# A transformer layer's opening: both halves of x first in 4 KB pieces, then conditioning, then weights; warming on a set tile; VectorE's opening list reordered

## The diff under test

SyncE issues both halves of x first and then the vectors, the identity, both halves of `ada1_w`, the mask, and the weight halves with sin and cos. The host lays x out so that a partition's two rows of a half lie together, 4 KB in one piece; the reads of x elsewhere follow that layout. `warm` now reads a tile that VectorE sets as its first instruction, in place of the identity and `ada1_w`; six such matmuls stand at the head of TensorE's list, one between the transposes, and four on the identity before the second conditioning half. All four x tiles are transposed ahead of the first conditioning half. VectorE makes the statistics of x first, makes the mask after the first gains, and makes the low parts of wq and wk later in its list; ScalarE makes the high parts of wq and wk one step later; GpSimd sets `pick` after the four `rstd1`, and makes wv's low part only after h is split.

```diff
--- before.py
+++ after.py
@@ -199,6 +199,7 @@
         row_in = [sem(f"row_in{i}") for i in range(2)]
         w_in = {(w, i): sem(f"{w}_in{i}") for w in ("wq", "wk", "wv") for i in range(2)} | {("wo", 0): sem("wo_in")}
         w_hi_done, w_lo_done = sem("w_hi_done"), sem("w_lo_done")
+        warm_set = sem("warm_set")
         const_set, cond_set, bq_scaled = sem("const_set"), sem("cond_set"), sem("bq_scaled")
         ada_done, ada_copied, ada_t_done = sem("ada_done"), sem("ada_copied"), sem("ada_t_done")
         ada_sum_done, gain_done, scaled_bias_done, norm_ready = sem("ada_sum_done"), sem("gain_done"), sem("scaled_bias_done"), sem("norm_ready")
@@ -501,10 +502,9 @@
 
             def warm(count):
 
-                pe.wait_ge(ident_in, 16)
-                pe.wait_ge(ada_in[0][0], 16)
+                pe.wait_ge(warm_set, 1)
                 for _ in range(count):
-                    nc.tensor.matmul(dense[0], ident[:], ada[0][:, 0, 0, :], start=True, stop=True)
+                    nc.tensor.matmul(dense[0][:, 0:HALF], h32_start[:, 0, 0:P], h32_start[:, 0, 0:HALF], start=True, stop=True)
 
 
             def transpose_norm2(b, t):
@@ -520,21 +520,24 @@
                 last.then_inc(tr2_done, 1)
 
 
+            def warm_ident(count):
+
+                pe.wait_ge(ident_in, 16)
+                for _ in range(count):
+                    nc.tensor.matmul(dense[0][:, 0:P], ident[:], ident[:], start=True, stop=True)
+
             def start():
+                warm(6)
                 transpose_start(0)
                 transpose_start(1)
+                warm(1)
+                transpose_start(2)
+                transpose_start(3)
                 conditioned(0, 0)
-                warm(1)
                 transpose_conditioned(0, 0)
-                transpose_start(2)
-                warm(1)
-                transpose_start(3)
-                warm(1)
-                warm(1)
+                warm_ident(4)
                 conditioned(0, 1)
                 transpose_conditioned(0, 1)
-                warm(1)
-                warm(1)
                 project(0, 0, 0, 0, range(0, 1))
                 project(0, 0, 1, 0, range(0, 1))
                 project(0, 0, 0, 0, range(1, 2))
@@ -1094,7 +1097,7 @@
             def load_ln(b, t):
 
                 act.wait_ge(tr_done, TT * b + t - 1)
-                act.dma_start(x_ln[:, t % 2, :], dram["x"][b, t * P:(t + 1) * P, :]).then_inc(ln_in[t % 2], 16)
+                act.dma_start(x_ln[:, t % 2, :], dram["x"][b, t // 2, :, t % 2, :]).then_inc(ln_in[t % 2], 16)
 
             def load_w1(col):
 
@@ -1122,13 +1125,13 @@
 
             def start():
                 copy_conditioned(0, 0)
-                weight_half_hi('wq', 0)
                 norm_start(0)
                 norm_start(1)
                 copy_conditioned(0, 1)
-                weight_half_hi('wk', 0)
+                weight_half_hi('wq', 0)
                 norm_start(2)
                 norm_start(3)
+                weight_half_hi('wk', 0)
                 weight_half_hi('wv', 0)
                 raw_qk(0, 0, 0)
                 raw_qk(0, 0, 1)
@@ -1604,29 +1607,30 @@
 
 
             def start():
+                nc.vector.memset(h32_start[:, 0, :], 1.0).then_inc(warm_set, 1)
                 nc.vector.memset(cond[:], 0.0).then_inc(cond_set, 1)
+                norm_stats(0, 0)
+                norm_stats(0, 1)
+                normed(0, 0)
+                norm_stats(0, 2)
+                normed(0, 1)
+                norm_stats(0, 3)
                 dve.wait_ge(vecs_in, 16)
                 dve.wait_ge(cond_set, 1)
                 nc.vector.tensor_copy(cond[:, :, 0:B], vecs[:, VECS['cond']].rearrange('p (c b) -> p c b', b=B)).then_inc(cond_set, 1)
                 nc.vector.tensor_scalar(vecs[:, VECS['bq']], vecs[:, VECS['bq']], SCALE, None, ALU.mult).then_inc(bq_scaled, 1)
-                norm_stats(0, 0)
-                norm_stats(0, 1)
-                normed(0, 0)
-                dve.wait_ge(mask_in, 16)
-                nc.vector.tensor_scalar(mask[:], mask8[:], 1.0, -MASKED, ALU.subtract, ALU.mult).then_inc(mask_set, 1)
-                normed(0, 1)
-                norm_stats(0, 2)
-                norm_stats(0, 3)
                 normed(0, 2)
                 normed(0, 3)
                 norm_params(0, 0)
+                dve.wait_ge(mask_in, 16)
+                nc.vector.tensor_scalar(mask[:], mask8[:], 1.0, -MASKED, ALU.subtract, ALU.mult).then_inc(mask_set, 1)
+                split_start(0)
+                norm_params(0, 1)
+                split_start(1)
                 weight_lo('wq')
-                split_start(0)
-                split_start(1)
-                norm_params(0, 1)
-                weight_lo('wk')
                 split_start(2)
                 split_start(3)
+                weight_lo('wk')
                 norm_stats(1, 0)
                 norm_stats(1, 1)
                 rotate(0, 0)
@@ -1965,7 +1969,6 @@
 
             def start():
                 pool.memset(eps[:], EPS).then_inc(const_set, 1)
-                set_pick()
                 pool.memset(half_power[:], -0.5).then_inc(const_set, 1)
                 pool.memset(f32(ones[:]), 1.0).then_inc(const_set, 1)
                 pool.wait_ge(const_set, 3)
@@ -1973,6 +1976,8 @@
                 rstd1(0, 1)
                 rstd1(0, 2)
                 rstd1(0, 3)
+                set_pick()
+                pool.wait_ge(h_lo_done, KC)
                 weight_half_lo('wv', 0)
                 rstd1(1, 0)
                 rstd1(1, 1)
@@ -2158,17 +2163,15 @@
 
             def load_ln(b, t):
                 sp.wait_ge(tr_done, TT * (b - 1) + t + 3)
-                sp.dma_start(x_ln[:, t % 2, :], dram["x"][b, t * P:(t + 1) * P, :]).then_inc(ln_in[t % 2], 16)
+                sp.dma_start(x_ln[:, t % 2, :], dram["x"][b, t // 2, :, t % 2, :]).then_inc(ln_in[t % 2], 16)
 
             def load_res(b):
                 sp.wait_ge(second_done, TILES * (UNITS - 1))
-                sp.dma_start(x_res[b][:], dram["x"][b].rearrange("(t p) n -> p t n", p=P)).then_inc(res_in, 16)
-
-            x0 = dram["x"][0].rearrange("(t p) n -> p t n", p=P)
+                sp.dma_start(x_res[b][:].rearrange("p (a t) n -> p a t n", a=2), dram["x"][b].rearrange("a p t n -> p a t n")).then_inc(res_in, 16)
 
             def load_first(t):
 
-                sp.dma_start(x_res[0][:, t:t + 2, :], x0[:, t:t + 2, :]).then_inc(x_in[t // 2], 16)
+                sp.dma_start(x_res[0][:, t:t + 2, :], dram["x"][0, t // 2]).then_inc(x_in[t // 2], 16)
 
             def load_half(name, half):
                 load_weight(name, slice(half * HALF, (half + 1) * HALF), w_in[name, half])
@@ -2202,23 +2205,23 @@
 
 
             def start():
+                load_first(0)
+                load_first(2)
                 load(vecs, 'vecs', vecs_in)
                 load(ident, 'ident', ident_in)
+                load_ada(0, 0)
+                load_ada(0, 1)
                 load(mask8, 'mask', mask_in)
-                load_first(0)
-                load_ada(0, 0)
-                load_first(2)
                 load_half('wq', 0)
-                load_ada(0, 1)
-                put_mask()
                 load_half('wk', 0)
                 load(sin, 'sin', consts_in)
+                load(cos, 'cos', consts_in)
+                load_half('wv', 0)
+                put_mask()
                 load_ln(1, 0)
-                load_half('wv', 0)
+                load_ln(1, 1)
                 ones_rows(1)
-                load_ln(1, 1)
                 first_mask_row()
-                load(cos, 'cos', consts_in)
                 load_half('wq', 1)
                 ones_rows(0)
                 load_half('wk', 1)
@@ -2376,7 +2379,8 @@
     in_maps = []
     for core in range(CORES):
         own = slice(core * B, (core + 1) * B)
-        arrays = shared | {"x": given["x"][own], "mask": mask[own], "vecs": packed_vectors(given, given["cond"][own])}
+        x = np.ascontiguousarray(given["x"][own].reshape(B, 2, 2, P, H).transpose(0, 1, 3, 2, 4))
+        arrays = shared | {"x": x, "mask": mask[own], "vecs": packed_vectors(given, given["cond"][own])}
         in_maps.append({f"in_{name}": a for name, a in arrays.items()})
 
     nc = bacc.Bacc("TRN2", target_bir_lowering=False, num_devices=1, dynamic_dma_scratch_size=64)
```

## The program it belongs to

```python
h = _ada_norm(x, cond, ln1_g, ln1_b, ada1_w, ada1_b)   # shift, scale = split(cond @ w + bw); LN(x) * (1 + scale) + shift
q, k, v = h @ wq + bq, h @ wk + bk, h @ wv + bv        # split into heads
q, k = _apply_rotary(q, sin, cos), _apply_rotary(k, sin, cos)
scores = q @ k.T / sqrt(HD);  scores = where(attn_mask, scores, -inf)
x = x + softmax(scores) @ v @ wo + bo
h = _ada_norm(x, cond, ln2_g, ln2_b, ada2_w, ada2_b)
x = x + gelu(h @ ff_w1 + ff_b1) @ ff_w2 + ff_b2
```

## Where the time went without the edit

| | before |
|---|---|
| time, median of 3 executions | 413.08 us (412.09 to 413.57) |
| span of the profiled execution, slowest core (core 4) | 410.2 us |
| spans of the 8 cores | 405.6 to 410.2 us |
| TensorE (PE) busy | 390.2 us, 95% |
| VectorE (DVE), ScalarE (ACT), GpSimd (POOL) busy | 59%, 59%, 35% |
| share of the chain that ended last | PE 84%, DVE 6%, DMA 3%, issue 2% |

### Profiler output for the unedited kernel

One profiled execution on the slowest core, in us unless ns is written; L12 is line 12 of the kernel. 1 busy time (PEld: TensorE's weight loads), 2 busy tenths in 40 slices (PEclk: granted clock), 3 DMA queues, 4 the chain that ended last, 5 costly groups with the idle time before them and its releaser, 6 DMA issues.

```text
span 410.2 us, 5836 instructions; the slowest of 8 cores (405.6 to 410.2 us)
## 1 busy us (share of the span) xinstructions
PE 390.2 (95%) x1960; PEld 291.2 (71%) x1960; DVE 243.3 (59%) x461; ACT 241.4 (59%) x527; POOL 141.8 (35%) x144
## 2 busy tenths in 40 slices
PE   1989979989999999999999999999999999999996
PEld 1568568645687657676554888888888888888885
DVE  3698978997988888878889574662301311111013
ACT  1355868898999999899976384574442122222220
POOL 3133975563779185830654400030314000000000
PEclk9999989998999999999999999999999999999999
DMA  7997555343251525264634580000000110000002
GB/s 204 304 298 241 146 138 118 82 112 83 62 123 41 141 66 119 50 136 130 185 127 141 194 245 12 0 0 2 1 2 0 42 62 0 0 2 0 0 2 103
DMA packets 21290, 38.08 MB, mean 93 GB/s; under 512 B 3960, under 2 KB 7546, under 8 KB 20428
## 3 DMA queue, kind: packets, MB, share of 16 engines
q1 hardware_dynamic: 18060, 31.41, 28.8%
q10 hardware_dynamic: 3200, 6.29, 4.7%
HBM read 23.50 MB, written 2.17 MB: 63 GB/s over the span
## 4 chain that ended last, share of the span: by engine, by line
PE 84%; DVE 6%; DMA 3%; issue 2%; POOL 1%; SPq 1%; ACT 1%; ACTq 0%; DVEq 0%; POOLq 0%
PE banks L970 21%; PE banks L977 21%; PE banks L380 9%; PE banks L456 7%; PE banks L472 6%; PE banks L487 6%; PE banks L404 5%; PE banks L392 5%; DMA x_res<-in_x 2%; DVE h_b L1586 1%; DVE h_t_lo L1404 1%; DMA q_stack<-q_stack 1%; PE banks L357 1%; PE banks L507 1%; POOL h_t_lo L1932 1%
## 5 line engine op out<-in xcount | busy, mean ns | idle before, releaser
L1474 DVE TENSOR_REDUCE neg_max<-banks 128x1 f32<-128x512 f32 x128 | 83.6, 682 | 17.4 <-PE banks L456 16.5
L1829 DVE TENSOR_TENSOR act_t_lo<-act,act_t_hi 128x512 fp32r<-128x512 f32 x32 | 22.6, 705 | 113.8 <-ACT act_t_hi L1319 113.8
L1065 ACT ACTIVATE banks<-banks,neg_max 128x512 f32<-128x512 f32 x128 | 85.2, 668 | 6.3 <-DVE neg_max L1474 5.8
L1058 ACT ACTIVATE probs<-banks 128x512 f32<-128x512 f32 x128 | 71.1, 601 | 14.4 <-PE banks L472 12.2
L1311 ACT ACTIVATE act<-banks,vecs 128x512 f32<-128x512 f32 x32 | 22.0, 688 | 97.7 <-PE banks L970 93.1
L456 PE MATMUL banks<-k_stack,q_stack 97*128 97x512 f32 x128 | 49.4, 417 | 3.4 <-issue 2.4
L970 PE MATMUL banks<-h_t_hi,w_hi 128*128 128x512 f32 x128 | 50.3, 393 | 0.5 <-POOL h_t_lo L1932 0.5
L970 PE MATMUL banks<-h_t_hi,w_lo 128*128 128x512 f32 x128 | 49.9, 390 | 0.0
L970 PE MATMUL banks<-h_t_lo,w_hi 128*128 128x512 f32 x128 | 49.8, 389 | 0.0
L977 PE MATMUL banks<-w_hi,act_t_lo 128*128 128x512 f32 x128 | 49.8, 389 | 0.0
L977 PE MATMUL banks<-w_hi,act_t_hi 128*128 128x512 f32 x128 | 49.8, 389 | 0.0
(11 more groups left out here) (147 smaller groups left out, 708.5 us busy)
## 6 DMA issues: line engine op xcount, KB each, us to landing
ada<-in_ada_w SPq DMA_DIRECT2D x4, 1024.0 KB, 11.2
w<-in_ff_w ACTq DMA_DIRECT2D x4, 1024.0 KB, 6.8
o<-recip_scratch SPq DMA_DIRECT2D x32, 64.0 KB, 2.1
w<-in_ff_w SPq DMA_DIRECT2D x2, 1024.0 KB, 8.5
out<-x_res SPq DMA_DIRECT2D x8, 256.0 KB, 2.1
q_stack<-part_hi SPq DMA_DIRECT2D x28, 64.0 KB, 2.0
k_stack<-part_hi SPq DMA_DIRECT2D x28, 64.0 KB, 2.0
q_stack<-q_stack SPq DMA_DIRECT2D x7, 256.0 KB, 3.1
```

Source lines behind the costliest of these rows:

```text
L1058: nc.scalar.activation(probs(u, s)[:, hh, :], second_bank(u, i)[0][:], ACT.Exp).then_inc(exp_done, 1)
L1065: nc.scalar.activation(first[i % 3][:], first[i % 3][:], ACT.Exp, bias=neg_max[:, half, i:i + 1], accum_out=sums[:, half, i:i + 1]).then_i ...
L1474: nc.vector.tensor_reduce(neg_max[:, half, i:i + 1], first[i % 3][:], AX_X, ALU.max, negate=True).then_inc(max_done, 1)
L1829: nc.vector.tensor_tensor(act_t[1][:, j % RING, :], act32[:, j % 2, :], f32(act_t[0][:, j % RING, :]), ALU.subtract).then_inc(act_lo_done, 1)
```

## Expected

It took TensorE as the bound: first projections ending at 27.7 us against about 29.0 gain 1.3 us, most of it kept and a small part lost, giving 411.9 us, in the range 409.5 to 414.5.

## Timing with the edit

The edit cost 0.96% of the run time.

| | before | after |
|---|---|---|
| time, median (lowest to highest) of 6 executions each | 412.32 us (411.28 to 413.57) | 416.39 us (415.07 to 417.71) |
| ratio to before | 1 | 1.0096, 95% interval 1.007 to 1.0123 |
| spans of the 8 cores, profiled execution | 405.6 to 410.2 us | 410.9 to 414.8 us |

The account below looks back on a forecast made before the run.

Parts of the forecast that it names:

- a gain in the opening of 1.3 us: First projections: twenty-one matmuls after wk's low part end at 27.7 us against about 29.0; chance 0.47 for a faster kernel.
- the strongest way to the other side: First projections cooled to 1.2 GHz: twelve to twenty matmuls cost 3 to 4 us, kernel about 415 us; slower given 0.23.
- the second conditioning half would land at 14.9 us in place of 18.9: Opening loads: with less ahead of it, the second conditioning half lands 4.0 us sooner, at about 14.9 us.
- The term of 1.25 MB: Opening loads: 0.5 MB of wq and about 0.75 MB of wk and sin no longer ahead, 4.0 us at 0.315 MB per us.
- the low part of wk would be ready at 22.9 us: VectorE's list: split 1 to 18.2, wq low to 19.4, two splits to 21.7, wk low to 22.9 us.
- gains at 17.1 us: After the conditioning: the gains are ready at 17.1 us, where the count of VectorE's list starts.
- the matmuls would then be 0.23 us apart: First projections on TensorE: twenty-one matmuls 0.23 us apart follow wk's low part and end at 27.7 us.
- two waits (3.2 and 2.8 us): TensorE in the opening: nearly idle from about 16.2 to 19.4 us and again from 20.1 to 22.9 us.
- the early x, the warming and the mask would move nothing on that path: Path to the first projections: the first x half, the warming and the mask change nothing there.
- later stages carry the shift: After the first projections: later stages, chained by program order, carry the shift; most of it kept, a small part lost.

## Afterwards

### Why the prediction was wrong

Forecast were 411.9 us, a gain in the opening of 1.3 us, and chances of 0.47 for faster; measured were 416.4 us, 4.1 us slower. What the forecast named as the strongest way to the other side, a low granted clock in the first projections and about 415 us, is the mechanism that came. Its figure for that case came close partly by luck: it priced the clock at 3 to 4 us and kept the gain of 1.3, while the clock cost 2.0 us there and there was no gain.

**The main cause.** The first projections need the high and low parts of wq and wk, which ScalarE and VectorE make. TensorE now waits longer for them, and around these waits its clock falls. On the slowest core it waits 3.00 us for wq's low part and 1.62 us for wk's; the granted clock is 0.50 from 25 to 30 us, where it was 1.00 before, and the products start 0.43 us apart in place of 0.23. With wk's high part moved ahead of the last two chunks in ScalarE's list and its low part ahead of them in VectorE's, and nothing else, the kernel took 414.7 us, 1.0035 times the kernel before in place of 1.0096. With only five matmuls that nobody reads put into the two waits, the start of the first wk product stayed at 24.4 us and the first bias pass (ScalarE's first step on a finished projection) came at 28.1 in place of 30.2 us: the clock's own part is 2.0 us there.

The wait for wq's low part, which is 3.0 us on every core, is not the lists' work alone. The new load order lets wq's half land 3.2 us later (17.8 against 14.6 us, medians of the cores), and ScalarE begins the high part within 0.03 us of the landing on every core. It is done at about 18.9 us, just as the gains come; only then does VectorE's list put one split of 1.06 us ahead of wq's low part. An estimate from these rows: putting that split back behind it would save about 1.1 of the 3.0 us. No kernel tried it, so how the loss divides between the load order and the lists stays open there. The wait for wk's low part is the lists' work: on the slowest core that half had landed at 21.3 us, and its low part was begun at 25.2, behind the last two splits. The 4 KB layout of x and GpSimd's list were not put back alone either.

**That the second conditioning half would land at 14.9 us in place of 18.9.** Wrong at both ends. Before, it had landed at 17.8 us on core 0 (issued at 4.44, 13.3 us to landing), and the matmuls of the conditioning began at 19.5 behind TensorE's own transposes and warming; a start on TensorE was read as a landing. After, it landed at 16.3 us. The gain in transfer is 1.5 us and not 4.0; as TensorE's list no longer stands in front, the half starts 3.1 us sooner all the same. The term of 1.25 MB was too large: it took wk and sin to be out of the way, but they were now issued 5.3 and 4.2 us sooner (at 4.88 and 6.52 us on core 0) and still mixed in. Up to the landing of the half about 3.9 MB had moved on core 0, against 4.15 before, 0.3 MB less.

**That the low part of wk would be ready at 22.9 us.** The count of VectorE's list (split, wq low, two splits, wk low: 5.8 us from the gains) was right, 5.5 us on the trace. It started from gains at 17.1 us, which came at about 18.9: 1.4 us of that is the later start of the conditioning, and the rest is the way from there to the gains, 2.6 us where the forecast had 2.2. So wk's low part was ready at about 24.4, 1.5 us later than forecast, and the first wk product starts at 24.4 us against 23.5 before, 0.9 us later in place of 0.6 sooner.

**That the matmuls would then be 0.23 us apart.** This was the step that failed most. The forecast saw two waits (3.2 and 2.8 us), saw a granted clock below 1.00 around a wait of 2.5 us in the kernel before, and still worked out its sum at the high clock. The waits came at 3.0 and 1.6 us, and on all eight cores the clock fell to its low level: seven to fourteen of the first 27 products ran 0.43 us apart, 2.0 us more in all. The pace is an outcome of the order, not a constant of the sum.

**That the early x, the warming and the mask would move nothing on that path.** It held for x and the warming; no run moved the mask. The identity lands at 8.8 us on core 0, behind both x halves, where it landed at 4.2, and TensorE waits for it, but the first conditioning half lands only at 12.6 us (11.4 before), so the wait is hidden. Without the six matmuls at the head the first wk product starts 0.2 us later. Over the whole kernel, though, these six are not free: the mean core is 0.8 us shorter without them (412.5 to 411.8 us, and 410.5 to 409.7 in the kernel with both edits named above).

**That later stages carry the shift.** It held for the loss, which even grew: 2.7 us at the first bias pass, 3.0 at the first split of the maxima (a step of the attention scores), 3.7 at the end. It did not hold for gains. With wk's parts moved up, the two waits bridged and the six matmuls left out, the first bias pass was level with the kernel before (27.6 against 27.5 us), yet the kernel took 414.8 us, 1.0035 times as long, and the mean core 0.9 us more. In the profile of that kernel 0.9 us are lost by the first split of the maxima (57.1 against 56.2), and they come through SyncE: VectorE's bias pass of the second unit starts 0.08 us after a copy issued by SyncE has landed, and SyncE's list slipped from 0.1 us ahead of the kernel before to 0.8 us behind between 37 and 47 us. What lengthens its issues there is not known. The clock between 50 and 110 us was lower in that profile too (15 low stretches against 7), but one profile of each kernel is little to count on, and why it falls more often stays open.

### What to carry to other kernels

When a load is brought forward, what it overtakes comes later, and so does the work that used to be done while waiting: here wq's low part was made for free in VectorE's wait for the conditioning, and with wq's load later and its place in the list behind the gains it no longer was. Count, for the first matmul of a stage, every operand by the list of the engine that makes it, and then ask how long TensorE stands still ahead of it, since that can decide at which clock the stage runs. A start on an engine isn't a landing: read the landing from the load's own issue and duration.

### What the runs showed of the hardware

- Loads issued together land late together, and not by bytes in issue order. On core 0 the identity, 64 KB issued at 2.12 us, landed 6.6 us later behind the 1 MB of x, where it took 3.1 us issued ahead of it. wq's half took 13.7 us in place of 11.4. The Trainium skill, page "DMA: Bandwidth & Descriptors", section "Queues, rings and completion order", says that data descriptors carry no barrier and completion isn't first in, first out; the trace agrees: sin, issued at 6.52 us, landed at 19.33, ahead of wk's half, which was issued at 4.88 and landed at 19.53; and about 3.9 MB had moved when the second conditioning half landed at 16.3 us, though only about 3.2 MB stood up to it in issue order.
- SyncE's own issues took longer where more loads were under way. After nine loads within 6 us the issue of sin took 4.37 us on core 0, from 6.52 to 10.89, and that of cos 1.47 us; in the kernel before they took 0.68 and 0.44 us. On the eight cores the issue of sin took 3.5 to 5.2 us after and 0.6 to 1.4 before. The timeline of SyncE on core 0 of the changed kernel:

```profile
4.88 1.60 SPq L2084 DMA_DIRECT2D wk<-in_wk  x1
6.52 4.37 SPq L2187 DMA_DIRECT2D sin<-in_sin  x1
10.94 1.47 SPq L2187 DMA_DIRECT2D cos<-in_cos  x1
```

- The granted clock fell around a wait of 3.0 us on all eight cores: inside it on six, 0.3 us ahead of it on core 1, after a stretch in which TensorE was busy for 1.5 of 5 us, and 0.4 us after its end on core 4. Where matmuls that nobody reads cut the waits to 0.4 and 0.6 us it stayed at 1.00. The length of one wait doesn't settle it: in the kernel before core 7 waited 2.90 us, up to 59.2 us, and its clock stayed at 1.00, while on core 1 the clock fell at 60.0 us, 0.8 us after a wait of 2.62 us.
